# Masked Gram logits: x loaded in halves inside SyncE's loop, W in three loads, and the last triples summed by VectorE as they are multiplied

## What was changed

SyncE's loop covers the groups 1 to 36 and loads each in two halves of 512 KB; group 0 (two halves) stands ahead of it and the last five groups (four quarters each) behind it. A half raises the semaphore of its first quarter; GpSimd raises those of the second quarters in advance. W is read in three loads of 40 rows instead of one of 120. TensorE runs ten warm-up matmuls instead of six. Of the three end pieces the first keeps its multiply, and ScalarE now sums all four of its triples; the seven triples of the other two are multiplied and summed on VectorE by one instruction each. The final group's reduction comes last on VectorE.

```diff
@@ -36,7 +36,9 @@
     ROUNDS = GROUPS // RING
     FINAL = GROUPS - 1
 
+
     QUARTERS = G // PIECE
+    HALF = 2 * PIECE
 
 
     END = GROUPS * G
@@ -45,9 +47,8 @@
     REST_PIECE = (TRIPLES - END) % APART
     ON_ACT = 9
 
-    END_ON_ACT = [2, 2, 2]
-    END_ON_DVE = APART * 2
-    WARM = 6
+    END_SPLIT = [0]
+    WARM = 10
     SUMS = TRIPLES + 1
 
 
@@ -60,7 +61,7 @@
 
     AHEAD = [2 if p % STEPS == STEPS - 1 else int(p >= BUFS) for p in range(PLACES)]
     assert REST and GROUPS % RING == 0 and RING == 2 * PRODS and PLACES == 2 * BUFS and max(ENDS) <= PIECE
-    assert END + END_ON_DVE == SUMS - (sum(ENDS) - sum(END_ON_ACT)) and APART <= BUFS
+    assert APART <= BUFS and STEP == HALF and QUARTERS == 4
     assert CHUNK <= 128 and LAST <= 128
 
     x_rest = x[K * TRIPLES:B, :, :].rearrange("b f d -> (b f) d")
@@ -152,13 +153,21 @@
 
         @block.sync
         def _(sp):
-            with sp.Fori(0, ROUNDS) as r:
-                freed = {n: sp.snap(r * 2 + n) for n in sorted({times_multiplied(g - RING, STEPS - 1) for g in range(RING)})}
-                for g in range(RING):
+            def load(g, first, parts):
+
+                size = G // parts
+                for a in range(0, G, size):
+                    sp.dma_start(x_ring[:, g, a:a + size, :], wide(first + a, size)).then_inc(x_loaded[g][a // PIECE], 16)
+
+            load(0, 0, 2)
+            with sp.Fori(0, ROUNDS - 1) as r:
+                freed = {n: sp.snap(r * 2 + n) for n in sorted({times_multiplied(g - RING, STEPS - 1) for g in range(1, RING + 1)})}
+                for g in range(1, RING + 1):
                     sp.wait_ge(multiplied[place(g, STEPS - 1)], freed[times_multiplied(g - RING, STEPS - 1)])
-                    for q in range(QUARTERS):
-                        sp.dma_start(x_ring[:, g, q * PIECE:(q + 1) * PIECE, :],
-                                     wide(r * (RING * G) + (g * G + q * PIECE), PIECE)).then_inc(x_loaded[g][q], 16)
+                    load(g % RING, r * (RING * G) + g * G, 2)
+            for g in range(GROUPS - RING + 1, GROUPS):
+                sp.wait_ge(multiplied[place(g, STEPS - 1)], times_multiplied(g - RING, STEPS - 1))
+                load(g % RING, g * G, QUARTERS)
             sp.wait_ge(end_cleared, 1)
             for i in range(APART):
                 triples = ENDS[i] - (i == REST_PIECE)
@@ -200,6 +209,9 @@
                 left, right = prods[:, :, 0:width // 2], prods[:, :, width // 2:width]
                 return nc.gpsimd.tensor_tensor(left, left, right, ALU.add)
 
+            for g in range(RING):
+                for q in range(1, QUARTERS, 2):
+                    pool.sem_inc(x_loaded[g][q], 16 * (ROUNDS - (g > 0)))
             pool.sem_inc(totals_ready, 1)
             pool.wait_ge(pad_cleared, 1)
             with pool.Fori(0, ROUNDS) as r:
@@ -259,9 +271,8 @@
                 columns(y_end[i], x_end[0:LANES, 0:ENDS[i], i, :]).then_inc(end_y_ready, 1)
 
             pe.wait_ge(act_summed[FINAL % PRODS], times_summed(FINAL))
-            pe.wait_ge(dve_summed[FINAL % PRODS], times_summed(FINAL))
-            pe.wait_ge(end_act_summed, APART)
-            pe.wait_ge(end_dve_summed, 1)
+            pe.wait_ge(end_act_summed, len(END_SPLIT))
+            pe.wait_ge(end_dve_summed, sum(ENDS[i] for i in range(APART) if i not in END_SPLIT) + 1)
             nc.tensor.matmul(end_totals[:, :], lane_sums[:, PAD + EARLY:PAD + SUMS], batch_ones[:, :],
                              start=True, stop=True).then_inc(end_totals_ready, 1)
 
@@ -275,7 +286,7 @@
             for s in range(PRODS):
                 dve.sem_inc(dve_summed[s], 1)
             dve.wait_ge(mask_ready, 1)
-            dve.wait_ge(w_loaded, 16)
+            dve.wait_ge(w_loaded, 16 * K)
             nc.vector.tensor_tensor(weights[:, :].rearrange("l (c f) -> l c f", c=K),
                                     w_lanes[:, :].rearrange("l (c f) -> l c f", c=1).broadcast_to([LANES, K, F]),
                                     mask[:, :].rearrange("l (c f) -> l c f", c=K), ALU.mult).then_inc(weights_ready, 1)
@@ -302,19 +313,21 @@
                     multiply(1)
             for i in range(APART):
                 dve.wait_ge(end_y_ready, i + 1)
-                nc.vector.tensor_tensor(end_products[:, 0:ENDS[i], i, :], y_end[i], x_end[0:LANES, 0:ENDS[i], i, :],
-                                        ALU.mult).then_inc(end_multiplied, 1)
-                if i == 0:
+                if i in END_SPLIT:
+                    nc.vector.tensor_tensor(end_products[:, 0:ENDS[i], i, :], y_end[i], x_end[0:LANES, 0:ENDS[i], i, :],
+                                            ALU.mult).then_inc(end_multiplied, 1)
                     dve.wait_ge(totals_ready, ROUNDS + 1)
                     nc.vector.tensor_copy(logits[:, :, :], totals[:, :, :]).then_inc(logits_ready, 1)
+                    continue
+                for u in range(ENDS[i]):
+                    at = PAD + END + u * APART + i
+                    nc.vector.scalar_tensor_tensor(end_products[:, u, i, :], y_end[i][:, u, :], 1.0,
+                                                   x_end[0:LANES, u, i, :], ALU.mult, ALU.mult,
+                                                   accum_out=lane_sums[:, at:at + 1]).then_inc(end_dve_summed, 1)
             dve.wait_ge(quartered, 1)
             nc.vector.tensor_reduce(lane_sums[:, PAD + FINAL * G + ON_ACT:PAD + FINAL * G + G],
                                     products[:, FINAL % PRODS, ON_ACT:G, 0:D // 4], AX.X, ALU.add)\
-              .then_inc(dve_summed[FINAL % PRODS], 1)
-            dve.wait_ge(end_multiplied, APART)
-            nc.vector.tensor_reduce(lane_sums[:, PAD + END + END_ON_DVE:PAD + SUMS],
-                                    end_products[:, :, :, :].rearrange("l u i d -> l (u i) d")[:, END_ON_DVE:SUMS - END, :],
-                                    AX.X, ALU.add).then_inc(end_dve_summed, 1)
+              .then_inc(end_dve_summed, 1)
             dve.wait_ge(end_totals_ready, 1)
             nc.vector.tensor_copy(end_logits[:, :], end_totals[:, :]).then_inc(end_logits_ready, 1)
 
@@ -326,7 +339,8 @@
                                                 accum_out=lane_sums[:, bass.ds(first_sum + j * apart, 1)])
                 return last
 
-            act.dma_start(w_lanes[:, :], bass.AP(w.tensor, 0, [[0, K], [F, F], [1, F]])).then_inc(w_loaded, 16)
+            for k in range(K):
+                act.dma_start(w_lanes[k * F:(k + 1) * F, :], w).then_inc(w_loaded, 16)
             act.wait_ge(zeros_ready, 1)
             nc.scalar.activation(warm[:, :], zeros[:, 0:1], ACT.Copy)
             for s in range(PRODS):
@@ -340,9 +354,9 @@
                         act.wait_ge(multiplied[place(g, k)], done[times_multiplied(g, k)])
                         last = sums(products[:, g, a:b, :], b - a, t * (PRODS * G) + (PAD + g * G + a))
                     last.then_inc(act_summed[g], 1)
-            for i in range(APART):
-                act.wait_ge(end_multiplied, i + 1)
-                sums(end_products[:, :, i, :], END_ON_ACT[i], PAD + END + i, APART).then_inc(end_act_summed, 1)
+            for n, i in enumerate(END_SPLIT):
+                act.wait_ge(end_multiplied, n + 1)
+                sums(end_products[:, :, i, :], ENDS[i], PAD + END + i, APART).then_inc(end_act_summed, 1)
             act.wait_ge(end_logits_ready, 1)
             act.dma_start(out[TRIPLES * K:B, :].rearrange("(p n) o -> p (n o)", p=1),
                           end_logits[LAST - 1:LAST, 0:REST]).then_inc(stored, 16)
```

## The program it belongs to

```python
# x: (2048, 40, 128) float32, W: (40, 40) float32
F = x.shape[1]
mask = jnp.triu(jnp.ones((F, F), dtype=x.dtype), k=1)
gram = jnp.einsum('bfd,bgd->bfg', x, x)
logit = jnp.einsum('bfg,fg->b', gram, W * mask)
return logit[:, None]                       # (2048, 1)
```

## The kernel as it stood

| what | value |
|---|---|
| median time of the kernel | 166.03 us |
| time of the profiled execution | 166.13 us |
| its span in the profile | 164.4 us |
| TensorE busy on matmuls | 157.8 us (96%) |
| VectorE busy | 126.1 us (77%) |
| ScalarE busy | 118.3 us (72%) |
| GpSimd busy | 51.4 us (31%) |
| HBM read | 44.76 MB, 272 GB/s over the span |

### One profiled run, no edit

The page is one execution under the profiler, slowest core; times in us unless marked ns, Lnnn a source line. Parts: engine busy times, 40 slices in busy tenths (PEclk is TensorE's granted clock), DMA queues, the critical chain, the costliest instruction groups (busy, mean ns, idle before and its releaser), DMA issues.

```text
span 164.4 us, 3043 instructions
## 1 busy us (share of the span) xinstructions
PE 157.8 (96%) x370; PEld 59.9 (36%) x370; DVE 126.1 (77%) x136; ACT 118.3 (72%) x770; POOL 51.4 (31%) x62
## 2 busy tenths in 40 slices
PE   7799999999999999999999999999999999999980
PEld 6334444444444443332323333333323243333330
DVE  1077888787887878888877888888788888877893
ACT  3056868788777888678777767777786677877782
POOL 3003423234332234322233422223343232233340
PEclk9999999999999999999999999999999999999998
DMA  3999999999999999999999999999999999999920
GB/s 104 285 291 290 292 291 291 291 290 291 290 290 290 290 290 290 290 290 291 290 290 290 290 290 291 290 290 291 290 290 290 290 290 290 290 290 291 290 56 2
DMA packets 90984, 44.79 MB, mean 272 GB/s; under 512 B 3606, under 2 KB 90982, under 8 KB 90982
## 3 DMA queue, kind: packets, MB, share of 16 engines
q1 hardware_dynamic: 90856, 44.76, 113.5%
q10 hardware_dynamic: 125, 0.02, 0.1%
HBM read 44.76 MB, written 0.01 MB: 272 GB/s over the span
## 4 chain that ended last, share of the span: by engine, by line
PE 87%; issue 5%; DVE 2%; DMA 2%; POOL 1%; POOLq 0%; DVEq 0%
PE y L225 87%; DMA w_lanes<-in_L_rec_W_dram 2%; DVE products L290 1%; POOL products L201 1%; DVE lane_sums L315 0%; POOLq L94 0%; DVE lane_sums L299 0%; PE totals L251 0%; DVE lane_sums L311 0%; DVE weights L279 0%; POOL staged_sums L217 0%; PE end_totals L265 0%; DVE end_logits L319 0%; DVEq L289 0%; POOLq L217 0%
## 5 line engine op out<-in xcount | busy, mean ns | idle before, releaser
L225 PE MATMUL y<-x_ring,weights 120*120 120x512 f32 x336 | 152.1, 613 | 0.9 <-DVE weights L279 0.9
L325 ACT ACTIVATE products<-products 120x128 f32<-120x128 f32 x378 | 111.2, 295 | 40.8 <-DVE products L290 40.8
L290 DVE TENSOR_TENSOR products<-y,x_ring 120x1024 f32<-120x1024 f32 x84 | 102.7, 1223 | 31.7 <-PE y L225 31.7
L225 PEld LDWEIGHTS y<-x_ring,weights 120*120 120x120 f32 x336 | 54.3, 184 | 93.5 <-DMA x_ring<-in_r_x_dram 56.5
L201 POOL TENSOR_TENSOR products<-products 120x448 f32<-120x448 f32 (+1 forms) x43 | 48.4, 1125 | 108.2 <-DVE products L290 108.1
L325 ACT ACTIVATION_READ_ACCUMULATOR products<-products x378 | 70.5, 187 | 0.0
L299 DVE TENSOR_REDUCE lane_sums<-products 120x448 f32 x42 | 25.6, 609 | 0.0
L234 PE MATMUL y<-zeros 120*120 120x128 f32 x12 | 2.9, 433 | 1.1 <-DVE zeros L270 1.1
L251 PEld LDWEIGHTS totals<-batch_ones,staged_sums 120*96 120x96 f32 x14 | 2.3, 162 | 3.6 <-issue 3.6
L234 PEld LDWEIGHTS y<-zeros 120*120 120x120 f32 x12 | 2.6, 319 | 1.1 <-DVE zeros L270 1.1
L331 ACT ACT_TABLE_LOAD x1 | 1.3, 1283 | 2.2 <-issue 2.2
(11 more groups left out here) (18 smaller groups left out, 4.1 us busy)
## 6 DMA issues: line engine op xcount, KB each, us to landing
x_ring<-in_r_x_dram SPq DMA_DIRECT2D x168, 256.0 KB, 5.4
x_end<-in_r_x_dram SPq DMA_DIRECT2D x2, 192.0 KB, 4.6
x_end<-in_r_x_dram SPq DMA_DIRECT2D x1, 256.0 KB, 5.4
x_end<-in_r_x_dram SPq DMA_DIRECT2D x1, 40.0 KB, 4.6
w_lanes<-in_L_rec_W_dram ACTq DMA_DIRECT2D x1, 18.8 KB
out_dram<-logits SPq DMA_DIRECT2D x1, 0.8 KB
out_dram<-logits SPq DMA_DIRECT2D x1, 6.8 KB
out_dram<-end_logits SPq DMA_DIRECT2D x1, 0.5 KB
```

The lines of the kernel that those rows point to most:

```text
L225: return nc.tensor.matmul(into, weights[:, :], moving, start=True, stop=True)
L290: nc.vector.tensor_tensor(products[:, g % PRODS, a:b, :], y[:, (g * STEPS + k) % BUFS, :, :], x_ring[0:LANES, g, a:b, :], ALU.mult)\
L325: last = nc.scalar.activation(prods[:, j, :], prods[:, j, :], ACT.Copy, accum_out=lane_sums[:, bass.ds(first_sum + j * apart, 1)])
```

## Expected

The prediction took the transfers of x, with the tail behind them, to set the end: 166.0 - 1.0 (fewer loads) + 0.3 (start) - 0.4 (tail) = 164.9 us, range 163.2 to 166.5.

## Measured

The kernel now needs 0.65% less time.

The kernel after takes 165.05 us (median of six runs, 164.78 to 165.46) against 166.12 us before (165.89 to 166.73), a ratio of 0.9935 with a 95% interval of 0.9917 to 0.9952: 1.07 us or 0.65% faster. The profiled execution took 165.2 us, with a span of 163.2 us.

The account below looks back on a forecast made before the run.

Parts of the forecast that it names:

- 74 fewer loads save half of 2.0 us in the stream: Stream of x: 168 loads become 94; the spared packets save 2.0 us if dear as data packets; half taken, 1.0 us less.
- The start costs up to 0.3 us: Start of the stream of x: a half must be issued before its data flow, adding up to 0.3 us.
- The warm-up and W's loads move only TensorE's start, which is made up: Start of TensorE: warm-up passes and W's loads shift only this, recovered at up to about 0.8 us a round.
- The last five groups in quarters shed the lag of the halves: End of the stream: the last five groups stay in quarters, so TensorE sheds a half's lag before the end.
- The tail gives 0.4 us: VectorE's tail: seven instructions at 0.2 to 0.25 us, 1.4 to 1.75 in all against 2.0; 0.4 us less.

## Afterwards

### Why the prediction was right in its sum and wrong in its steps

The kernel got 1.07 us faster, and 1.1 us was forecast (164.9 us, measured 165.05), but the forecast reached it by errors that cancelled, so that it came this close is luck: it took 0.7 us in all from loading in halves, which gave nothing that can be measured, and about 0.5 us came from two parts of the change that it had priced as a loss or as nothing.

- **Main cause.** The largest part is the tail: with VectorE's seven combined instructions alone the kernel took 165.60 us against 166.11 us, 0.51 us less (interval 0.23 to 0.68). The rest, about half, is shown in part. VectorE's last multiply of a full group came 0.44 us sooner in the trace of the kernel after, while a late round of 48 matmuls took 21.59 us in both kernels: the stream of x ended sooner, but ran no faster. Two parts of the change were tried for this. Writing out SyncE's groups alone, which starts the first load at 0.81 instead of 1.16 us, took 165.78 us, 0.33 us less (interval 0.13 to 0.42), but in its trace that multiply came no sooner (157.15 us against 157.14). Putting W back into one load in the kernel after cost 0.24 us, with intervals that overlap. The three sum to 1.08 us, closer than their intervals of 0.1 to 0.3 us to a side can bear; the ten warm-up matmuls were not tried apart.
- **"74 fewer loads save half of 2.0 us in the stream": failed.** It priced a load's own packets like half a data packet each. With all groups back in quarters, and 1,184 packets more on SyncE's queue, the kernel after took 165.00 us against 165.05 us, and a round of 48 matmuls 21.59 us either way. Their price is nothing that can be measured: this step was 1.0 us too hopeful.
- **"The start costs up to 0.3 us": failed, and in its sign.** The prediction looked at the size of the first load and not at what stood ahead of it. A load written ahead of the loop starts 0.34 us sooner, and its 512 KB were in at 4.87 us, against 5.98 us for the first two quarters before. With quarters from the first load on the kernel after took as long (165.00 us), so the size of the first load has no price that can be measured. Holding the first load back from 0.82 to 1.77 us took 165.28 us, about 0.4 us more (the two intervals just meet): the last transfer engine was 0.89 us later near 14 us, but only 0.40 us later at the end.
- **"The warm-up and W's loads move only TensorE's start, which is made up": half of it failed.** TensorE's start is made up: it began 1.85 us later, at 6.82 us, and from the fourth round both kernels run at 21.59 us. (The round of 20.81 us that the prediction took for the first is the second; the first took 23.33 us, part of it at half the rate.) But W's load touches the stream itself. W's queue has 125 packets in the kernel before and 152 after: 120 rows in both, and 3 completions against 30. So the one load of 120 rows lies on three transfer engines with 40 rows each, and each of the three loads of 40 rows on ten engines with 4 rows each. A load of x is complete only with its last engine, and the engines that carry W are late with theirs: with W read once as 120 rows in the kernel after, three of the 16 landings of an early load of x, as many as there are engines with W, came 0.82 to 0.93 us behind the first. With W read three times in this way three came 2.05 to 2.18 us behind, and the kernel took 165.91 us, 0.8 us more than with W read once, each relative to the kernel before of its session. The Trainium skill's page "DMA: Bandwidth & Descriptors", section "Why a DMA increments its semaphore by 16 and not by 1", gives the count: the largest number up to 16 that divides the outermost dimensions, so 3 for three copies and 10 for 40 rows, and "only the full 16 means 'all data landed'". This case agrees, with 3 and 30 completion packets.
- **"The last five groups in quarters shed the lag of the halves": held.** With halves the sixth round of matmuls began at 114.16 us, with quarters throughout at 113.47 us, but VectorE's last full multiply came at 156.70 and 156.78 us.
- **"The tail gives 0.4 us": right, a little small.** The seven instructions go at 0.21 us each, inside the estimate of 0.2 to 0.25; the stretch from VectorE's last full multiply to the logits shrank by 0.60 us, and alone the tail gave 0.51 us.

What stays open: the two small parts, 0.33 and 0.24 us, are near the difference between two executions of one kernel (the last full multiply came at 157.14 and 157.53 us with the same stream). The run with W three times shows the mechanism of the second. That the first acts through an earlier end of the stream rests on the medians and on the run with the first load held back; the trace of the groups written out alone does not show it.

### What to carry to other kernels

When a stream of transfers bounds the kernel at an unchanging rate, look at when it starts and at the transfer engine that lies furthest back. Keep a small side load spread over many engines: three loads of 40 rows were worth 0.24 us over one of 120 by the medians, and two more such loads of 120 rows cost 0.8 us. Put the first load ahead of any loop (0.33 us here, by the medians). Loads of 512 KB instead of 256 KB were worth nothing: price a load's own packets from the rate of the rounds, not from their count. In the tail, where VectorE works almost without a pause, one instruction that multiplies and sums (0.21 us for 128 elements) in place of a multiply and a later sum shows in full: 0.60 us in the trace, 0.51 us by the medians.

### What the runs showed of the hardware

- The distance between the first and the last transfer engine's landing of a load is largely kept. In the trace of before the 16 landings of one quarter lie 1.56 us apart in the third pass over the ring and 1.57 us apart in the last, while the total stays at 290 GB/s.
- In the kernel after the distance grew once, from 0.56 us to 1.07 us, between the halves that were complete at 19.4 and 21.7 us. Just ahead, at 18.6 us, the trace has one 8 KB packet of 0.42 us, a size that no load of the kernel has, on the queue that the page lists as instruction. With W in one load the step is the same (1.00 to 1.53 us, the packet at 19.0 us), and with VectorE's seven combined instructions alone, where the last full multiply came 0.39 us later than before, it goes from 1.46 to 1.90 us with such a packet at 25.0 us. Other traces have such packets without a step (before, at 19.0 us), and that they are the cause was not tried.
- TensorE's first matmuls after the wait for W ran at half the rate in the kernel before: weight loads start 0.85 us apart from 6.8 to 9.4 us, and 0.43 us apart from 10.1 us. The trace's rows of the granted clock begin at 9.98 us, with 1.00, the level of 2.4 GHz; ahead of that no row stands, and the doubled distance fits the level of 1.2 GHz. In the kernel after the rows begin at 5.91 us, ahead of the first matmul on x, and the weight loads are 0.43 us apart at once. With six warm-up matmuls they begin at 8.90 to 9.98 us in three traces, with ten at 4.63 to 7.22 us in five. It shows no cost at the end, because the stream sets the pace from the fourth round on.

The timeline of TensorE's weight loads, before and then after:

```profile
6.82 0.32 PEld L225 LDWEIGHTS y<-x_ring,weights 120*120 120x120 f32 x1 [0.52 <-issue]
7.67 0.32 PEld L225 LDWEIGHTS y<-x_ring,weights 120*120 120x120 f32 x1 [0.53 <-issue]
...
10.11 0.18 PEld L225 LDWEIGHTS y<-x_ring,weights 120*120 120x120 f32 x1 [0.41 <-issue]
10.54 0.18 PEld L225 LDWEIGHTS y<-x_ring,weights 120*120 120x120 f32 x1 [0.25 <-issue]
```

```profile
7.34 0.18 PEld L237 LDWEIGHTS y<-x_ring,weights 120*120 120x120 f32 x1 [0.25 <-issue]
7.77 0.18 PEld L237 LDWEIGHTS y<-x_ring,weights 120*120 120x120 f32 x1 [0.25 <-issue]
```
